# Weight transfers of a recurrent layer ordered by kind, with the first block in two parts

**Trace summary.** One profiled execution on the slowest core, in us unless ns is written; L12 is line 12 of the kernel. 1 busy time (PEld: TensorE's weight loads), 2 busy tenths in 40 slices (PEclk: granted clock), 3 DMA queues, 4 the chain that ended last, 5 costly groups with the idle time before them and its releaser, 6 DMA issues.

```text
span 397.2 us, 6318 instructions; the slowest of 8 cores (388.6 to 397.2 us)
## 1 busy us (share of the span) xinstructions
PE 374.1 (94%) x1894; PEld 170.3 (43%) x1894; DVE 254.7 (64%) x428; ACT 128.8 (32%) x177; POOL 66.2 (17%) x131
## 2 busy tenths in 40 slices
PE   3794979999999999999999999999999999999995
PEld 1461434444444444444444444444444444444443
DVE  2553478887787777777887777766666533444433
ACT  1431335344343353353334333332122322221121
POOL 1541133231231131232122111200100000000000
PEclk9998889999999999999999999999999999999999
DMA  6999995998879788979929517795910154444522
GB/s 191 189 187 184 203 253 155 215 210 153 175 177 185 132 190 185 165 163 189 174 75 166 106 26 134 130 234 141 175 40 1 40 155 149 154 139 160 158 82 87
DMA packets 35834, 59.84 MB, mean 151 GB/s; under 512 B 21072, under 2 KB 21328, under 8 KB 33488
## 3 DMA queue, kind: packets, MB, share of 16 engines
q0 software_dynamic: 4832, 25.17, 36.9%
q1 hardware_dynamic: 11664, 29.37, 23.2%
q10 hardware_dynamic: 19296, 4.82, 8.5%
HBM read 73.50 MB, written 6.29 MB: 201 GB/s over the span
## 4 chain that ended last, share of the span: by engine, by line
PE 86%; DMA 9%; POOL 2%; DVE 1%; issue 1%; ACT 0%; DVEq 0%; POOLq 0%; ACTq 0%
PE pv L281 35%; PE pk L281 26%; PE pk L377 10%; PE pr L281 10%; DMA w_kvr<-w 8%; PE pm L294 2%; DMA outr<-x 1%; PE pt L275 1%; DVE s_st L407 1%; POOL w_kvr L693 1%; POOL s_rstd L681 0%; POOL w_kvr L689 0%; ACT xn L550 0%; DVE y_sb L532 0%; POOL s_nmr L684 0%
## 5 line engine op out<-in xcount | busy, mean ns | idle before, releaser
L281 PE MATMUL pk<-xnt,w_kvr 128*128 128x512 bf16 (+1 forms) x528 | 123.8, 378 | 9.4 <-DMA w_kvr<-w 9.4
L281 PE MATMUL pv<-xnt,w_kvr 128*128 128x512 bf16 (+1 forms) x528 | 122.8, 376 | 0.0
L471 DVE TENSOR_TENSOR_SCAN y_sb<-s_dec,carry,kv_sb 128x512 f32<-128x512 f32 x64 | 82.2, 1285 | 5.5 <-DVE kv_sb L464 0.5
L281 PEld LDWEIGHTS pk<-xnt,w_kvr 128*128 128x128 bf16 x528 | 50.0, 98 | 72.2 <-issue 20.5
L281 PEld LDWEIGHTS pv<-xnt,w_kvr 128*128 128x128 bf16 x528 | 52.1, 99 | 60.4 <-issue 3.1
L464 DVE TENSOR_TENSOR kv_sb<-k_sb,pv 128x512 f32<-128x512 f32 x64 | 44.0, 687 | 40.7 <-PE pv L281 39.0
L581 ACT COPY k_sb<-pk 128x512 f32<-128x512 f32 x64 | 37.5, 586 | 91.3 <-PE pk L281 88.3
L377 PE MATMUL pk<-xnt,w_m 128*128 128x512 bf16 x192 | 45.4, 379 | 0.0
L281 PE MATMUL pr<-xnt,w_kvr 128*128 128x512 bf16 x192 | 45.4, 379 | 0.0
L281 PE MATMUL pv<-outr,w_o 128*128 128x512 bf16 (+1 forms) x192 | 44.5, 375 | 0.0
L613 ACT ACTIVATE k_sb<-pk,s_bias 128x512 f32<-128x512 f32 x24 | 16.5, 688 | 62.4 <-PE pk L377 62.4
(11 more groups left out here) (56 smaller groups left out, 184.1 us busy)
## 6 DMA issues: line engine op xcount, KB each, us to landing
wst<-wsel POOLq DMA_DIRECT2D x16, 1024.0 KB, 9.5
outr<-x SPq DMA_DIRECT2D x20, 512.0 KB, 8.0
w_kvr<-w POOLq DMA_DIRECT2D x12, 512.0 KB, 16.2
xbuf<-x SPq DMA_DIRECT2D x12, 512.0 KB, 8.5
xbuf<-xt SPq DMA_DIRECT2D x24, 256.0 KB, 3.2
yt<-kv_sb SPq DMA_DIRECT2D x12, 256.0 KB, 2.2
yt<-y_sb SPq DMA_DIRECT2D x11, 256.0 KB, 2.2
w_o<-wo POOLq DMA_DIRECT2D x2, 1024.0 KB, 14.0
```

Source lines behind the costliest of these rows:

```text
L281: mm = e.matmul(bank[:, lo:hi], weights[:, base + db * P: base + (db + 1) * P], moving[:, db * CH + lo: db * CH + hi], start=(db == 0), st ...
L471: e.tensor_tensor_scan(out=y_sb[n % 2][:, 1:1 + CH], data0=s_dec[:, eb:eb + 1].broadcast_to((P, CH)), data1=kv_sb[n % 2][:], initial=carry ...
```

**Starting point.**

- median of 3 runs: 399.2 us (397.93 to 407.95)
- profiled execution: 398.89 us
- its span on the slowest core (core 3): 397.2 us
- TensorE busy on that core: 374.1 us (94%)
- VectorE, ScalarE, GpSimd busy: 254.7, 128.8, 66.2 us
- chain that ended last: TensorE 86%, DMA 9%, of it w_kvr<-w 8%

**Computes.**

```python
xn = layernorm(x)                              # x: 4 x 4096 x 1024, f32
k, v = xn @ Wk.T, xn @ Wv.T                    # 1024 x 1024 each
r = sigmoid(xn @ Wr.T)
kv = k * v
# along the sequence: out_t = state + exp(time_first) * kv_t
#                     state = exp(-exp(time_decay)) * state + kv_t
s = (r * out) @ Wo.T
Wsel = W[ids]                                  # 8 of 32 adapters
g = silu(einsum('k,kod,bsd->bso', weights, Wsel, xn) + weights @ b[ids])
y = x + s * g
```

**Modification.** The weights in DRAM and in SBUF are now twelve equal pieces of 2 x 1024 columns, each either k and v of one block or r of two blocks, in the order in which the core loads them. The even cores keep the order of before. The odd cores load kv0 to kv7 and then r0 to r3. Every piece is one transfer with one semaphore q_w[i], but piece 0 is two: k (q_k0) and then v (q_w[0]). The numbers in x_after count pieces instead of blocks: the same transfers as before on the even cores, on the odd ones kv1, kv2, kv3, kv4, kv5 instead of kv2, kv3, kv4, kv5, kv5. SyncE starts row tiles 2 and 3 only once tile 0 has landed. The host lays out the weights accordingly; in the part of the diff that is left out it renames a variable and hands each core its half's array.

```diff
@@ -34,7 +34,8 @@
 C_TDEC, C_TFIR, C_SELW, C_SELP, C_BSEL, C_MASK = 0, 8, 16, 24, 26, 90
 N_CST = 122
 
-W_EB = 3 * D
+N_W = NB + NB // 2
+W_POS = 2 * D
 
 
 class Half:
@@ -43,18 +44,28 @@
 
 
 
-    def __init__(self, n_warm, n_main, lead, ring_from, x_after, mix_slots, wo_slots, ahead, rest):
+    def __init__(self, n_warm, n_main, lead, ring_from, weights, x_after, mix_slots,
+                 wo_slots, ahead, rest):
         self.n_warm = n_warm
         self.n_main = n_main
         self.n_chunk = n_warm + n_main
         self.lead = lead
         self.ring_from = ring_from
+        self.weights = weights
         self.x_after = x_after
         self.mix_at = {slot: u for u, slot in enumerate(mix_slots)}
         self.wo_at = {slot: h for h, slot in enumerate(wo_slots)}
         self.ahead = ahead
         self.rest = rest + [("f", n_main - 1, ob) for ob in range(NB - N_END, NB)]
         self.n_rest = len(rest)
+
+    def kv_pos(self, eb):
+
+        return self.weights.index(("kv", eb))
+
+    def r_pos(self, i):
+
+        return self.weights.index(("r", i))
 
     def cols(self, m):
 
@@ -125,9 +136,12 @@
     return order
 
 
-FIRST = Half(0, 5, 3, 6, [2, 3, 4, 5, 5], list(range(12, 38, 2)) + [44, 52, 60], [32, 36],
+KV = [("kv", eb) for eb in range(NB)]
+R = [("r", i) for i in range(NB // 2)]
+FIRST = Half(0, 5, 3, 6, KV[0:3] + R[0:1] + KV[3:4] + R[1:2] + KV[4:6] + R[2:3] + KV[6:8] + R[3:4],
+             [2, 4, 6, 7, 7], list(range(12, 38, 2)) + [44, 52, 60], [32, 36],
              [(m, ob) for m in range(3) for ob in range(NB)], first_rest())
-SECOND = Half(5, 3, 3, 2, [2, 3, 4, 5, 5],
+SECOND = Half(5, 3, 3, 2, KV + R, [1, 2, 3, 4, 5],
               [13, 17, 21, 25, 29, 33, 37, 40, 43, 46, 49, 51, 54, 57, 60, 62],
               [54, 58],
               [], [("f", m, ob) for m in range(3) for ob in range(NB)][:-N_END])
@@ -139,7 +153,7 @@
 
     d_x = nc.dram_tensor("x", [SEQ, D], F32, kind="ExternalInput").ap()
     d_xt = nc.dram_tensor("xt", [D, TOK], F32, kind="ExternalInput").ap()
-    d_w = nc.dram_tensor("w", [NB, P, W_EB], F32, kind="ExternalInput").ap()
+    d_w = nc.dram_tensor("w", [N_W, P, W_POS], F32, kind="ExternalInput").ap()
     d_wo = nc.dram_tensor("wo", [2, P, 4 * D], F32, kind="ExternalInput").ap()
     d_wsel = nc.dram_tensor("wsel", [N_MIX, P, 8 * CH], F32, kind="ExternalInput").ap()
     d_cst = nc.dram_tensor("cst", [P, N_CST], F32, kind="ExternalInput").ap()
@@ -149,7 +163,7 @@
     es = ExitStack()
     sb = lambda name, shape, dt: es.enter_context(nc.sbuf_tensor(name, shape, dt))
 
-    w_kvr = sb("w_kvr", [P, NB * W_EB], BF16)
+    w_kvr = sb("w_kvr", [P, N_W * W_POS], BF16)
     w_o = sb("w_o", [P, NB * D], BF16)
     w_m = sb("w_m", [P, NB * D], BF16)
     xnt = [sb(f"xnt{i}", [P, NB * CH], BF16) for i in range(MAX_MAIN)]
@@ -193,8 +207,8 @@
     q_cst = sem("q_cst")
     q_ident = sem("q_ident")
     q_x = [sem(f"q_x{i}") for i in range(N_ROWS)]
-    q_w = [sem(f"q_w{i}") for i in range(NB)]
-    q_wr = [sem(f"q_wr{i}") for i in range(NB // 2)]
+    q_k0 = sem("q_k0")
+    q_w = [sem(f"q_w{i}") for i in range(N_W)]
     q_wo = [sem(f"q_wo{i}") for i in range(2)]
     q_mix = [sem(f"q_mix{i}") for i in range(2)]
     q_xt = [sem(f"q_xt{i}") for i in range(6)]
@@ -308,20 +322,21 @@
         transposes(1, head_bank[1], head_bank[1])
         spin(3)
         e.wait_ge(v_xnt, 2)
-        e.wait_ge(q_w[0], 16)
+        e.wait_ge(q_k0, 16)
         product(pk[0], w_kvr, 0, rows, 0, HC)
         transposes(2, head_bank[2], head_bank[2])
+        e.wait_ge(q_w[0], 16)
         product(pv[0], w_kvr, D, rows, 0, HC)
         e.wait_ge(q_w[1], 16)
-        product(pk[1], w_kvr, W_EB, rows, 0, HC)
+        product(pk[1], w_kvr, W_POS, rows, 0, HC)
         transposes(3, head_bank[3], last_head_bank)
-        product(pv[1], w_kvr, W_EB + D, rows, 0, HC)
+        product(pv[1], w_kvr, W_POS + D, rows, 0, HC)
         e.wait_ge(a_head, 1)
         e.wait_ge(v_xnt, TPC)
         product(pk[0], w_kvr, 0, rows, HC, CH).then_inc(t_k, 1)
         product(pv[0], w_kvr, D, rows, HC, CH).then_inc(t_v, 1)
-        product(pk[1], w_kvr, W_EB, rows, HC, CH).then_inc(t_k, 1)
-        product(pv[1], w_kvr, W_EB + D, rows, HC, CH).then_inc(t_v, 1)
+        product(pk[1], w_kvr, W_POS, rows, HC, CH).then_inc(t_k, 1)
+        product(pv[1], w_kvr, W_POS + D, rows, HC, CH).then_inc(t_v, 1)
         for c in range(half.n_chunk):
             m = c - half.n_warm
             rows = xnt[half.xnt_slot(c)]
@@ -332,21 +347,23 @@
                     e.wait_ge(q_tr[1], 16 * (c - 1))
             for eb in range(NB):
                 n = NB * c + eb
+                kv = half.kv_pos(eb)
                 if n >= 2:
                     if c == 0:
-                        e.wait_ge(q_w[eb], 16)
+                        e.wait_ge(q_w[kv], 16)
                     e.wait_ge(a_k, n - 1)
-                    product(pk[n % 2], w_kvr, eb * W_EB, rows).then_inc(t_k, 1)
+                    product(pk[n % 2], w_kvr, kv * W_POS, rows).then_inc(t_k, 1)
                     if n == LATE:
                         transposes(LATE, pm[:].bitcast(BF16), pm[:].bitcast(BF16))
                     e.wait_ge(v_kv, n - 1)
-                    product(pv[n % 2], w_kvr, eb * W_EB + D, rows).then_inc(t_v, 1)
+                    product(pv[n % 2], w_kvr, kv * W_POS + D, rows).then_inc(t_v, 1)
                 if m >= 0:
+                    r = half.r_pos(eb // 2)
                     if m == 0 and eb % 2 == 0:
-                        e.wait_ge(q_wr[eb // 2], 16)
+                        e.wait_ge(q_w[r], 16)
                     if NB * m + eb >= 2:
                         e.wait_ge(a_r, NB * m + eb - 1)
-                    product(pr[n % 2], w_kvr, eb * W_EB + 2 * D, rows).then_inc(t_r, 1)
+                    product(pr[n % 2], w_kvr, r * W_POS + eb % 2 * D, rows).then_inc(t_r, 1)
                 t = tile_at(n, half.tiles())
                 if t is not None and t != LATE and not by_transfer(t):
                     transposes(t, pt, pt)
@@ -685,37 +702,24 @@
                         scalar1=s_rstd[t % 2][:], scalar2=-1.0,
                         op0=ALU.mult, op1=ALU.mult).then_inc(g_nmr, 1)
 
-    def load_kv(e, eb):
-        e.dma_start(out=w_kvr[:, eb * W_EB: eb * W_EB + 2 * D],
-                    in_=d_w[eb, :, 0:2 * D]).then_inc(q_w[eb], 16)
-
-    def load_r(e, i):
-        e.dma_start(
-            out=w_kvr[:].rearrange("p (b c) -> p b c", c=W_EB)
-            [:, 2 * i:2 * i + 2, 2 * D:W_EB],
-            in_=d_w[2 * i:2 * i + 2, :, 2 * D:W_EB].rearrange("b p c -> p b c")
-        ).then_inc(q_wr[i], 16)
+    def load_w(e, i):
+        e.dma_start(out=w_kvr[:, i * W_POS:(i + 1) * W_POS], in_=d_w[i]).then_inc(q_w[i], 16)
 
     def gpsimd_opening(e):
         e.memset(s_half[:], -0.5).then_inc(g_half, 1)
         e.wait_ge(g_half, 1)
         e.wait_ge(q_x[0], 16)
-        load_kv(e, 0)
+        e.dma_start(out=w_kvr[:, 0:D], in_=d_w[0, :, 0:D]).then_inc(q_k0, 16)
+        e.dma_start(out=w_kvr[:, D:W_POS], in_=d_w[0, :, D:W_POS]).then_inc(q_w[0], 16)
         scale_and_shift(e, 0)
-        load_kv(e, 1)
+        load_w(e, 1)
         scale_and_shift(e, 1)
-        load_kv(e, 2)
+        load_w(e, 2)
         scale_and_shift(e, 2)
-        load_r(e, 0)
+        load_w(e, 3)
         scale_and_shift(e, 3)
-        load_kv(e, 3)
-        load_r(e, 1)
-        load_kv(e, 4)
-        load_kv(e, 5)
-        load_r(e, 2)
-        load_kv(e, 6)
-        load_kv(e, 7)
-        load_r(e, 3)
+        for i in range(4, N_W):
+            load_w(e, i)
 
     def gpsimd_program(e, half):
         def load_mix(u):
@@ -763,8 +767,11 @@
 
         @block.sync
         def _(e):
-            for t in range(TPC):
-                load_rows(e, t, t)
+            load_rows(e, 0, 0)
+            load_rows(e, 1, 1)
+            e.wait_ge(q_x[0], 16)
+            load_rows(e, 2, 2)
+            load_rows(e, 3, 3)
             either(e, sync_program)
             sync_ending(e)
 
@@ -790,8 +797,12 @@
         w = np.asarray(w, np.float32)
         return w.reshape(NB, P, NB, P).transpose(0, 3, 2, 1).reshape(NB, P, D)
 
-    w = np.ascontiguousarray(np.concatenate(
-        [blocks(L0_attn_Wk), blocks(L0_attn_Wv), blocks(L0_attn_Wr)], axis=2))
+    wk, wv, wr = blocks(L0_attn_Wk), blocks(L0_attn_Wv), blocks(L0_attn_Wr)
+    part = {("kv", eb): np.concatenate([wk[eb], wv[eb]], axis=1) for eb in range(NB)}
+    part.update({("r", i): np.concatenate([wr[2 * i], wr[2 * i + 1]], axis=1)
+                 for i in range(NB // 2)})
+    w = [np.ascontiguousarray(np.stack([part[name] for name in half.weights]))
+         for half in (FIRST, SECOND)]
     wo = np.ascontiguousarray(
         blocks(L0_attn_Wo).reshape(2, 4, P, D).transpose(0, 2, 1, 3).reshape(2, P, 4 * D))
 
...
```

More of the change, by code:

```diff
@@ L822 @@
         xt = np.zeros((D, TOK), np.float32)
-        part = x[b, 0:TOK] if h == 0 else x[b, TOK:SEQ]
-        xt[:, TOK - part.shape[0]:] = part.T
```

(4 more changed lines are left out.)

**Estimate beforehand.** The odd cores were taken to end last (core 3, 397.2 us); 10 to 12 us off and 2 back put them near 387. Even cores then set the end near 390.5: 399.2 becomes 391.3 us, range 387.5 to 395.5.

**After the run.** Change in run time: +6.4%.

The changed kernel takes 426.25 us (median of 4 runs, 421.07 to 429.62), against 403.57 us for the runs of the kernel before that stand beside it; the ratio is 1.064, with a 95% interval of 1.051 to 1.077. It is slower by 6%, where 391.3 us and a change within 2% or faster had been forecast. (The median of before is lifted here by a disturbed run of 470.11 us, which the ratio leaves out.)

A forecast was written before the change was run, and what follows sets the result against it.

The forecast's parts named there:

- The odd cores wait for weights in chunk 0: Odd cores, chunk 0: TensorE stands still for weights ahead of blocks 3, 4 and 6, 9.4 us in all.
- With the r transfers moved to the end, at 4.5 us a transfer, block 7 starts near 46 us instead of 57.84: Odd cores, chunk 0: with k and v in front, block 7 starts earlier, so 10 to 12 us leave these cores.
- The r transfers fall into chunk 1 and cost 2 us at the first mix: Odd cores, chunk 1: the postponed r transfers may delay the first mix; 2 us are given back.
- The odd cores end near 387 us, then the even cores set the end, near 390.5 us: End of the kernel: the slowest core goes from 397.2 to about 390.5 us, a cut of 6.7 to 8 us.
- The split and the held-back rows change little: Opening, even cores: splitting block 0 gives nothing; holding rows 2 and 3 back speeds the start or delays tile 2 a little.
- The other side: Chunks 1 and 2: r, x rows and mix weights collide, withheld rows hurt even cores; 9 us or more back, 400 us; 0.02.

**Why the prediction was wrong.**

**The cause.** The change made the kernel 6% slower (ratio 1.064) because it put the odd cores' first three transposing transfers (DMA transposes issued from ScalarE's queue), those of row tiles 8 to 10 for chunk 2, beside a GpSimd queue that was still full. Before, the last weight packet started at 60.4 us on core 1 and the first mix packet at 67.3 us. The first transposing transfer was issued at 61.7 us and its packets ran from 64.3 to 65.7 us, inside that pause. After, chunk 0 ran sooner, so the first was issued at 53.8 us, while r weights, rows of x and from 62.5 us the first mix weights kept the DMA engines busy. It took 52.3 us to land instead of 10.2 at most, the issue of the next held ScalarE for 32.0 us, and TensorE stood still for 31.4 us. Three runs show it. With chunk 2 transposed on TensorE and all else as changed the kernel took 392.4 us. With the kernel before left as it was but for two more 1 MB reads at the end of the weight queue it took 426.9 us. With the old order of the weights put back on the odd cores and the rest of the change kept it took 408.0 us. The kernel before took 399.8 to 400.1 us beside these.

**The odd cores wait for weights in chunk 0: right.** The 9.4 us of waits for weights on core 3 shrank to 0.9 us.

**With the r transfers moved to the end, at 4.5 us a transfer, block 7 starts near 46 us instead of 57.84: right.** It started at 47.56 us on core 3, and at 45.46 on core 1, where the kernel before had 55.22. The forecast gain of 10 to 12 us was there, 10.3 us on core 3, at that point of the program.

**The r transfers fall into chunk 1 and cost 2 us at the first mix: this is the step that failed.** It looked only at who waits for bytes. The first mix did wait 2.3 us for its weights on core 1, as said. But the same window holds the first transposing transfers, which landed in 4 to 10 us before, and the forecast didn't ask whether they would still find GpSimd's queue empty, as the first of them had for its 1.4 us of packets. The kernel before had issued the first of them only 1.3 us behind the last weight packet (60.4 against 61.7 us). The term missing from the sum measured 31.4 us of standstill and some 4 us of low clock.

**The odd cores end near 387 us, then the even cores set the end, near 390.5 us: missed in the changed kernel,** whose odd cores ended last, at 410.7 to 425.2 us. With the three tiles of chunk 2 transposed on TensorE, which takes away the term that the sum left out, all cores ended between 387.3 and 390.2 us in the profiled execution, an even one last, and the kernel took 392.4 us, 1.1 us from the forecast of 391.3. So the rest of the sum holds there. The even cores' gain from the change itself was small: core 0 went from 388.6 to 387.4 us. Core 2 went from 391.4 to 402.2 us, with a transposing transfer that took 30.1 us and a standstill of 13.3 us.

**The split and the held-back rows change little: wrong by some 8 us.** With the order on the odd cores put back but the layout, the split and the held-back rows kept, the kernel took 408.0 us against 400.1 before (ratio 1.021, 1.009 to 1.033). In its profiled execution core 3 ended last, at 402.9 us against 397.2: it stood still for 3.9 us for a transposing transfer of 16.5 us, and 1.5 us more went to the matmuls behind it (3.36 us instead of 1.89). That is 5.4 of its 5.7 us, so slow transposing transfers carry most of the loss there too. Which of layout, split and held-back rows brings them on wasn't tried.

**The other side.** The strongest way to slower was named as r, rows and mix weights colliding in chunks 1 and 2, at 400 us with a chance of 0.02. The collision and its place were right, but on core 1 weights, rows and mix weights went together at 270 GB/s from 62 to 70 us when no transposing transfer was among them. The fourth party made it 426 us, and both chance and size were far too low.

**What stays open.** Why the whole DMA traffic drops from 224 to 86 GB/s, once a transposing transfer is caught between busy queues (the DMA jam), isn't settled. One such transfer in flight is enough (with never more than one the kernel still took 420.1 us). Meeting a mix transfer need not bring it: with the r transfers moved to blocks 19 to 31 the first such meeting on core 1 passed, and on core 7 the trouble came at 138 us, where r and mix transfers alternated (411.7 us). But no weights need be left in the queue either. On core 2 of the changed kernel the last weight packet started at 58.4 us, and the slow transposing transfers came behind 85.9 us, when a mix transfer began while the second transposing transfer was under way (84.2 to 92.4 us). The longer weight queue is thus one way into the jam, the one that the change opened on the odd cores, and not the only one. Nor is the kernel before surely free of it: in two of seven runs of it one even core took 403.4 and 401.5 us where the others took 388 to 393, and no trace of these was kept. Not every core falls into it in each run: with the r transfers moved, core 3 spanned 384.0 us and core 7 408.6.

**What to carry to other kernels.**

Before transfers are reordered or started sooner, list what else shares the DMA engines in the window that they move to, small-packet transfers above all, and see how wide the pause is in which those now run. Here it was 6.9 us wide on core 1 (60.4 to 67.3 us), and the change issued the first of them 8 us sooner than before, with no pause to run in. A transfer that is issued from an engine with other duties is a risk of its own, since its issue can block that engine (32 us here) and through it the one that sets the pace. Starting the next stage 10 us sooner pays only when what it needs is free by then: the same change with three tiles transposed on TensorE, 0.45 us each, in place of three transfers gives 1.8% (interval 0.8 to 2.8%) instead of costing 6.4%.

**What the runs showed of the hardware that was not expected.**

- A DMA transpose of a 128x1024 bf16 tile takes 3.1 us from issue to landing in the quiet, and up to 52.3 us beside two busy queues. The Trainium skill's page "Advanced Engine Details and Errata", in "X-Bar Transpose (TRN2)", says that transposing DMAs are as fast as regular ones. In the quiet the trace agrees: 3.1 us for these 256 KB, and a median of 3.2 us for the 256 KB transfers of xt. In the jam it does not, and the measurement decides: 52.3 us for the 256 KB beside some 41 us for a mix transfer of 1 MB, which crawled too.
- Beside weight and row packets, transposing packets went through at 83 in 4 us, and with GpSimd's queue empty at 1,056 in 2 us, 60 row packets beside them.
- In the jam single 8 KB mix packets lasted up to 16.8 us where most take 0.62 us, and the traffic of the core fell to 86 GB/s with work waiting in three queues.
- The issue of a DMA transpose from ScalarE's queue, 1.2 to 1.7 us on core 1 otherwise, lasted 32.0 us while the one before it crawled.
- TensorE's granted clock, 1.00 (2.4 GHz) from 54 to 68 us on core 1, was 0.59 in the mean from 68 to 93 us, when the engine stood still, and eight matmuls behind the standstill took 3.40 us instead of 1.89.
